# Reordering the setup ahead of a 512-step recurrence on one core

## The chip, the cores and the metric

The kernel runs on one NeuronCore of a Trainium2 chip. The metric is device time of one execution in microseconds (us). Before the change three runs gave a median of 1273.86 us, from 1273.16 to 1276.39.

## What is computed

Two layers over `x` of shape 32 x 512 x 512 (batch, sequence, features), each added to its input:

```python
# layer 0: a linear map, scaled per batch row
ys = y / sqrt(512)
d = rsqrt(einsum('bi,io->bo', ys * ys, weight * weight) + 1e-8)
x = x + einsum('bsi,io->bso', x * ys[:, None, :], weight) * d[:, None, :]
# layer 1: a recurrence over the sequence, h0 = y (the same conditioning input)
xw = einsum('ntd,dh->nth', x, Wx) + b
h_t = tanh(xw_t + h_{t-1} @ Wh)
x = x + hs
```

## The kernel before

The 512 steps are cut into 32 blocks of 16 steps (`STEPS`). Features lie on the 128 partitions in four chunks (`FC`), and a block has 512 columns, 16 steps by 32 batch rows. Five engines run their own programs and are tied by semaphores. The pipeline has three stages: in the steps of block i the kernel does the recurrence of block i, both matrix products of block i+1, and the loading, turning and scaling of block i+2. `run_blocks` therefore starts at block -2. Blocks -2 and -1 have no recurrence and are the setup. The order of small work inside a block is written by hand in tables by step (L170 to L177), which the change leaves alone.

The products have almost fp32 accuracy: each fp32 operand is split into a high part and a low part (the rest), and three matmuls are summed (`product`, L638). The names end in `_hi` and `_lo`. ScalarE makes the high parts (`xs_high` L519, `x1_high` L526, the weights in its setup, L552 and L563), and VectorE or GpSimd subtract to make the low parts (`xs_low` L242, `x1_low`, `wx_low`). The recurrence uses fp16 pairs: `Wh` is scaled by a power of two found from its largest magnitude and split in `wh_hi`, `wh_lo`; the state is in `h_parts`.

The setup, in the order of each engine's queue:

- **SyncE** loads cond, w0, x of block 0, wx, wh, four DMAs each (L209 to L215), then x of blocks 1 and 2 as the row buffer comes free.
- **TensorE** runs dummy matmuls on zeros (`warm_up`, L601), the 32 small matmuls for the variance (`setup_variance`, L617), more dummy matmuls, then in block -1 the eight units of layer 0 for block 0 (`layer0_unit`, L648: six matmuls each) and the eight units of layer 1 (`layer1_unit`, L661), with the 16 small products of `Wh` with h0 (`setup_recurrence`, L627) between them.
- **VectorE** turns cond, squares three chunks of w0, makes two low parts, turns and scales x (`setup_first_products`, L329), computes d (`setup_d`, L375) and the largest magnitude of `Wh` in each partition (`setup_wh_max`, L345), runs `first_block` (L390): scale layer 0's result (`scale_out`), turn block 1's x (`turn_in`), low parts, and in `setup_wh` (L354) the scaling and the split of `Wh`.
- **GpSimd** squares one chunk, makes low parts, and takes the maximum over the partitions (`partition_all_reduce`, L277). In block -1 it runs for each of the four chunks `x1_sum` (L248: layer 0's result plus x) and then `scale_in` (L236: block 1's x times y), and after them four `xs_low`.
- **ScalarE** makes high parts of w0, x, wx, puts `Wh` into a buffer in another column order (`wh_cols`, L566), loads the table of tanh, and runs `x1_high`, `xs_high` for block 1, and `xw_out` (L533: the product plus the bias).

The first step of the recurrence has a zero state on TensorE; the product with h0 is added to `xw` by L415 instead. TensorE starts block 0 behind `wh_ready` (L715), and VectorE's first operation of it behind `xw_ready` (L485).

## Time and profile before

| | |
|---|---|
| median of the runs | 1273.86 us |
| the profiled execution, its own time | 1276.19 us |
| its span in the trace | 1274.1 us |
| TensorE busy (PE) | 1252.0 us, 98% |
| VectorE (DVE), ScalarE (ACT), GpSimd (POOL) busy | 977.8, 570.1, 654.0 us |
| chain that ended last | PE 96%, DVE 2%, issue 1%, POOL 1% |

PE is TensorE's matmuls and PEld its weight loads. The chain that ended last is followed back from the last instruction: at each step to what released it. "issue" in it is time in which the engine waited for nothing that the profile shows. The span starts with the first instruction, so a start time in a row says how far into the execution it stands.

### The profile page before, as it was taken

The page shows a single profiled execution, that of the slowest core. Times are in us where ns is not written, and L with a number is a line of the kernel's source. Part 1 is how long each engine was busy: PE and PEld are TensorE (multiplying, and loading weights), DVE is VectorE, ACT ScalarE, POOL GpSimd, SP SyncE. Part 2 cuts the span into 40 slices and gives each one's busy share as a digit, 9 for nine tenths or more (in the row PEclk, how much of TensorE's full clock was granted, in tenths as well). Part 3 has the DMA queues.
Part 4 walks back from the last instruction along what each step waited for, and adds up shares of the span by engine and source line. Part 5 has one row for each costly group of instructions (what it writes and reads, how often), then busy time and mean ns, then how long its engine had stood idle before and what let it go on. Part 6 is the DMA issues. An engine that isn't in the chain of part 4 may idle for free.

```text
span 1274.1 us, 49061 instructions
## 1 busy us (share of the span) xinstructions
PE 1252.0 (98%) x19692; PEld 1016.2 (80%) x19692; DVE 977.8 (77%) x4775; ACT 570.1 (45%) x2449; POOL 654.0 (51%) x513
## 2 busy tenths in 40 slices
PE   9699999999999999999999999999999999999997
PEld 7588888888888888888888888888888888888875
DVE  7677777787777787777778777778777777877766
ACT  3134444444444444444444444444444444444432
POOL 4644555654555565455465555556545556555410
PEclk9699999999999999999999999999999999999999
DMA  8103322212322321232331232232133223123112
GB/s 167 33 3 68 68 52 68 65 28 63 68 57 64 69 48 39 68 68 52 69 68 25 62 69 56 64 68 50 37 68 68 52 69 68 33 55 68 26 28 51
DMA packets 139939, 73.46 MB, mean 58 GB/s; under 512 B 6976, under 2 KB 138176, under 8 KB 139712
## 3 DMA queue, kind: packets, MB, share of 16 engines
q1 hardware_dynamic: 139136, 70.35, 24.8%
q8 instruction: 153, 2.51, 0.8%
q14 instruction: 74, 0.61, 0.2%
q10 hardware_dynamic: 576, 0.00, 0.0%
HBM read 36.77 MB, written 33.55 MB: 55 GB/s over the span
## 4 chain that ended last, share of the span: by engine, by line
PE 96%; DVE 2%; issue 1%; POOL 1%; DMA 0%; SPq 0%; ACT 0%; POOLq 0%; DVEq 0%
PE mm_ps L643 21%; PE rec_ps L703 19%; PE mm_ps L645 18%; PE mm_ps L644 18%; PE rec_ps L684 17%; PE mm_ps L615 1%; DMA w_raw<-in_L_cond_weight_dram 0%; PE h_ps L634 0%; POOL x L251 0%; DVE x L333 0%; DVE xs L342 0%; POOL xs L239 0%; DVE x_t L421 0%; DVE wh_max L348 0%; DVE w_lo L337 0%
## 5 line engine op out<-in xcount | busy, mean ns | idle before, releaser
L541 ACT ACTIVATE h_parts<-pre 128x64 f16<-128x64 f32 x1024 | 254.9, 249 | 644.0 <-DVE pre L459 644.0
L452 DVE SCALAR_TENSOR_TENSOR pre_hi<-rec_ps,wh_down,xw 128x64 f32<-128x64 f32 x1024 | 243.9, 280 | 198.6 <-PE rec_ps L703 196.1
L684 PEld LDWEIGHTS rec_ps<-h_parts,wh_lo 128*128 128x128 f16 x8192 | 239.6, 96 | 138.9 <-issue 130.9
L703 PE MATMUL rec_ps<-h_parts,wh_hi 128*128 128x64 f16 x8192 | 323.8, 192 | 0.3 <-DVE lo_max L467 0.2
L251 POOL TENSOR_TENSOR x<-zd,x_t 128x512 f32<-128x512 f32 x128 | 164.3, 1283 | 287.5 <-DVE zd L430 280.3
L684 PE MATMUL rec_ps<-h_parts,wh_lo 128*128 128x32 f16 x8192 | 290.9, 177 | 0.8 <-ACT xw L536 0.8
L703 PEld LDWEIGHTS rec_ps<-h_parts,wh_hi 128*128 128x128 f16 x8192 | 271.3, 97 | 2.3 <-DVE lo_max L467 0.3
L467 DVE CUSTOM_DVE_ANT_1 h_parts<-h_ps,h_parts 128x64 f16<-128x64 f32 x1024 | 204.2, 214 | 67.5 <-ACT h_ps L542 56.0
L459 DVE SCALAR_TENSOR_TENSOR pre<-rec_ps,wh_down_lo,pre_hi 128x64 f32<-128x64 f32 x1024 | 239.2, 275 | 0.0
L643 PE MATMUL mm_ps<-x_hi,wx_lo 128*128 128x512 f32 x512 | 223.5, 437 | 10.3 <-DVE wx_lo L400 8.9
L256 POOL TENSOR_TENSOR x_lo<-x,x_hi 128x512 fp32r<-128x512 f32 x124 | 159.7, 1288 | 138.9 <-ACT x_hi L531 138.9
L643 PE MATMUL mm_ps<-xs_hi,w_lo 128*128 128x512 f32 x512 | 221.4, 432 | 0.3 <-DVE xs_lo L381 0.3
L542 ACT ACTIVATE h_ps<-pre 128x64 f32<-128x64 f32 x1024 | 214.4, 209 | 0.0
L245 POOL TENSOR_TENSOR xs_lo<-xs,xs_hi 128x512 fp32r<-128x512 f32 x127 | 169.3, 1335 | 76.1 <-ACT xs_hi L524 76.1
L645 PE MATMUL mm_ps<-x_lo,wx_hi 128*128 128x512 f32 x512 | 203.0, 396 | 0.0
L645 PE MATMUL mm_ps<-xs_lo,w_hi 128*128 128x512 f32 x512 | 201.6, 394 | 0.0
L644 PE MATMUL mm_ps<-x_hi,wx_hi 128*128 128x512 f32 x512 | 201.2, 393 | 0.0
L644 PE MATMUL mm_ps<-xs_hi,w_hi 128*128 128x512 f32 x512 | 199.8, 390 | 0.0
L239 POOL TENSOR_TENSOR xs<-x_t,ys_t 128x512 f32<-128x512 f32 x124 | 160.7, 1296 | 47.4 <-DVE x_t L421 47.4
L643 PEld LDWEIGHTS mm_ps<-x_hi,wx_lo 128*128 128x128 f32 x512 | 97.7, 191 | 22.6 <-DVE wx_lo L400 9.4
L645 PEld LDWEIGHTS mm_ps<-x_lo,wx_hi 128*128 128x128 f32 x512 | 96.9, 189 | 21.6
L645 PEld LDWEIGHTS mm_ps<-xs_lo,w_hi 128*128 128x128 f32 x512 | 96.0, 188 | 21.3
(64 smaller groups left out, 1126.8 us busy)
## 6 DMA issues: line engine op xcount, KB each, us to landing
x_rows<-in_x_dram SPq DMA_DIRECT2D x128, 256.0 KB, 5.2
out_dram<-y_rows SPq DMA_DIRECT2D x256, 128.0 KB, 3.0
w_raw<-in_L_cond_weight_dram SPq DMA_DIRECT2D x4, 256.0 KB, 4.5
wx_raw<-in_L_cond_Wx_dram SPq DMA_DIRECT2D x4, 256.0 KB, 8.5
wh_raw<-in_L_cond_Wh_dram SPq DMA_DIRECT2D x4, 256.0 KB, 10.6
bias_t<-in_L_cond_b_dram ACTq DMA_DIRECT2D x4, 0.5 KB, 2.0
cond_rows<-in_cond_dram SPq DMA_DIRECT2D x4, 16.0 KB, 1.7
```

Source lines behind the costliest of these rows:

```text
L245: g.tensor_tensor(xs_lo[:, :, cols], xs_columns(grp), xs_hi[:, :, cols].bitcast(FP32), ALU.subtract).then_inc(xs_lo_ready, 1)
L251: g.tensor_tensor(x1[:, par, m, :], zd[:, m % 2, :], x_t[:, par, m].rearrange("p t b -> p (t b)"), ALU.add).then_inc(x1_ready, 1)
L452: v.scalar_tensor_tensor(out=pre_hi[:, HALVES[half]], in0=rec_ps[half][:, :, 0, 0:B], scalar=wh_down[:], in1=xw[:, par, HALVES[half], s * ...
L459: v.scalar_tensor_tensor(out=pre[:, HALVES[half]], in0=rec_ps[half][:, :, 1, 0:B], scalar=wh_down_lo[:], in1=pre_hi[:, HALVES[half]], op0= ...
L467: v.tensor_tensor_reduce(out=h_parts[:, HALVES[half], 1, :], in0=h_ps[:, HALVES[half], s % (2 * GROUP), :], in1=h_parts[:, HALVES[half], 0 ...
L541: a.activation(h_parts[:, HALVES[half], 0, :], pre[:, HALVES[half]], ACT.Tanh).then_inc(h_hi_ready[half], 1)
L542: a.activation(h_ps[:, HALVES[half], s % (2 * GROUP), :], pre[:, HALVES[half]], ACT.Tanh).then_inc(h_ready[half], 1)
L643: mm(mm_ps[m][:], w_l[:, k, cols(m)], v_h[:, k, :], start=(k == 0), stop=False)
L644: mm(mm_ps[m][:], w_h[:, k, cols(m)], v_h[:, k, :], start=False, stop=False)
L645: last = mm(mm_ps[m][:], w_h[:, k, cols(m)], v_l[:, k, :], start=False, stop=(k == FC - 1))
L684: mm(rec_ps[half][:, m % 2, 1, 0:B], wh_lo[:, k, cols(m)], h_parts[:, k, 0, :], start=(m % 2 == 0 and k == 0), stop=False, skip_group_chec ...
L703: last = mm(rec_ps[half][:, m % 2, :, 0:B], wh_hi[:, k, cols(m)], h_parts[:, k, :, :], start=False, stop=(m % 2 == 1 and k == FC - 1), ski ...
```

## The change

Only the setup is rewritten. The loads on SyncE are now x of block 0 in two halves of eight steps, w0 in two halves of its contraction, wh, wx; cond is loaded by ScalarE's queue ahead of the bias. TensorE's warm-up is twelve turns in one piece; layer 0 of block 0 runs contraction half 0 for all four output chunks and then half 1, with the variance and one new matmul behind the first two. That matmul multiplies a matrix of ones by the per-partition maxima (of `Wh` and of cond), so that every partition has their sum, which bounds the maximum; `partition_all_reduce` goes. h0 is split into an fp16 pair in `h_parts` and goes through the ordinary first step, so `setup_recurrence`, its evacuation and L415 go. The squares of w0 and the scaling and split of `Wh` move to ScalarE in pieces of one chunk, with the subtraction on VectorE. Block 1's x is turned at the end of `first_block`. Cut to its core:

```diff
@@ sync
-            for q in range(NQ):
-                sp.dma_start(cond_rows[quarter(q)], cond_quarters[q]).then_inc(cond_in, 16)
-            load_weight(w0_raw, w0, w0_in)
-            load(0)
+            load_first()      # 2 halves x 4 DMAs: x_first_half, x_loaded
+            load_w0()         # 2 halves x 4 DMAs: w0_in[0], w0_in[1]
+            load_weight(wh_raw, wh, wh_in)
             load_weight(wx_raw, wx, wx_in)
-            load_weight(wh_raw, wh, wh_in)
@@ gpsimd
                 if i_is(i, -2):
-                    (square of w0 chunk 0; w0_lo chunks 2, 3)
                     for grp in range(NG - 1):
                         xs_low(0, grp)
                     (wx_lo chunks 0, 1)
-                    pool.wait_ge(max_ready, 1)
-                    g.partition_all_reduce(wh_max_all[:], wh_max[:], P, bass.bass_isa.ReduceOp.max).then_inc(max_all_ready, 1)
                     return
                 if i_is(i, -1):
                     for m in range(FC):
                         x1_sum(0, m, 1 - par)
-                        scale_in(1, m, par)
-                    for grp in range(NG):
-                        xs_low(1, grp)
+                    scale_in(1, 0, par)
+                    for grp in range(1, NG):
+                        scale_in(1, grp, par)
+                        xs_low(1, grp - 1)
+                    xs_low(1, NG - 1)
@@ vector
+            v.tensor_reduce(maxima[:, 1:2], cond_t[:].rearrange("p c b -> p (c b)"), AX.X, ALU.max, ...)
+            # block -2: turn and scale x group by group, then
+                w0_low(0)
+                (xs_lo of the last group)
+                for k in range(1, FC):
+                    w0_low(k)
+            # block -1: setup_wh_max, d_var, then
+            def setup_scales():
+                dve.wait_ge(max_summed, 1)
+                link(v.tensor_copy(max_sums[:], max_ps))
+                link(v.tensor_single_scalar(exps[:], max_sums[:].bitcast(I32), 23, op=ALU.logical_shift_right))
+                link(v.tensor_scalar(exps[:], exps[:], 32.0, None, ALU.max))
+                v.tensor_scalar(exps_up[:], exps[:], -1.0, 268.0, ALU.mult, ALU.add)
+                link(v.tensor_scalar(exps_down[:], exps[:], -14.0, None, ALU.add))
+                v.tensor_single_scalar(ups[:].bitcast(I32), exps_up[:], 23, op=ALU.logical_shift_left).then_inc(ups_ready, 1)
+                link(v.tensor_single_scalar(downs[:].bitcast(I32), exps_down[:], 23, op=ALU.logical_shift_left))
+                link(v.tensor_scalar(downs_lo[:], downs[:], 1.0 / LO, None, ALU.mult))
+            def setup_first_state():
+                dve.wait_ge(ups_ready, 1)
+                link(v.tensor_scalar(cond_up_t[:], cond_t[:], cond_up, None, ALU.mult))
+                link(v.tensor_copy(h_parts[:, :, 0, :], cond_up_t[:]))
+                v.tensor_tensor(first_down[:], wh_down, downs[:, 1:2], ALU.mult)
+                link(v.tensor_tensor(first_down_lo[:], wh_down_lo, downs[:, 1:2], ALU.mult))
+                v.tensor_tensor_reduce(out=h_parts[:, :, 1, :], in0=cond_up_t[:], in1=h_parts[:, :, 0, :], scale=LO, ...
+                                       ).then_inc(h_hi_ready[0], 1)
@@ vector, first_block
-                for m in range(FC):
-                    scale_out(0, m)
-                    turn_in(1, m, 1)
-                    if m:
-                        x1_low(m - 1)
-                    if m < 2:
-                        wx_low(m + 2)
-                x1_low(FC - 1)
-                setup_wh()
-                dve.wait_ge(xw_ready, FC)
-                dve.wait_ge(first_done, FC)
-                link(v.tensor_tensor(xw[:, 0, :, 0:B], setup_ps, xw[:, 0, :, 0:B], ALU.add))
+                scale_out(0, 0)
+                wx_low(2)
+                scale_out(0, 1)
+                setup_first_state()
+                x1_low(0)
+                scale_out(0, 2)
+                x1_low(1)
+                scale_out(0, 3)
+                wx_low(3)
+                x1_low(2)
+                x1_low(3)
+                for k in range(FC):
+                    turn_in(1, k, 1)
+                    wh_difference(k)
@@ scalar, block -2
+                    for grp in range(NG - 1):
+                        xs_high(0, grp)
+                    act.wait_ge(w0_in[0], NQ * 16)
+                    w0_high(0)
+                    xs_high(0, NG - 1)
+                    w0_high(1)
+                    act.wait_ge(w0_in[1], NQ * 16)
+                    for k in (2, 3):
+                        w0_high(k)
+                    for k in range(FC):
+                        a.activation(part_chunks(w_sq, k), raw_chunks(w0_raw, k), ACT.Square).then_inc(w_sq_ready, 1)
@@ scalar, block -1 (after d_root, wx_hi and the load of the tanh table)
-                    (wh_cols before the table; x1_high(0, 0..3))
+                    act.wait_ge(wh_in, NQ * 16)
+                    act.wait_ge(ups_ready, 1)
+                    wh_scaled(0)
+                    wh_scaled(1)
+                    x1_high(0, 0, 0)
+                    wh_scaled(2)
+                    wh_scaled(3)
+                    x1_high(0, 1, 0)
+                    wh_high(0)
+                    wh_high(1)
+                    x1_high(0, 2, 0)
+                    wh_high(2)
+                    x1_high(0, 3, 0)
+                    wh_high(3)
                     for grp in range(NG):
                         xs_high(1, grp)
+                        act.wait_ge(wh_diff_ready, grp + 1)
+                        a.activation(wh_lo[:, grp, :], wh_diff[:, grp, :], ACT.Copy, scale=LO).then_inc(wh_ready, 1)
                     for m in range(FC):
                         xw_out(0, m, 0)
@@ tensor
                 if i_is(i, -2):
-                    warm_up(9)
-                    setup_variance()
-                    warm_up(5)
-                    pe.wait_ge(w0_ready, FC)
+                    warm_up(12)
+                    first_layer0()
+                    return
+                if i_is(i, -1):
+                    first_layer1()
+                    return
                 if i_is(i, 0):
-                    pe.wait_ge(wh_ready, 1)
+                    pe.wait_ge(wh_ready, FC)
+            def setup_max_sums():
+                pe.wait_ge(ones_ready, 1)
+                pe.wait_ge(max_ready, 2)
+                mm(max_ps, ones[:], maxima[:], start=True, stop=True).then_inc(max_summed, 1)
+            def first_layer0():
+                pe.wait_ge(xs_hi_ready, NG)
+                pe.wait_ge(xs_lo_ready, NG)
+                for half in range(2):
+                    pe.wait_ge(w0_ready, 2 * half + 2)
+                    for m in range(FC):
+                        last = product(m, half, w0_hi, w0_lo, xs_hi, xs_lo)
+                        if half:
+                            last.then_inc(z_done, 1)
+                        elif m == 1:
+                            setup_variance()
+                            setup_max_sums()
```

The operations of the 512 steps, their order and their waits stay as they are; only the first step reads its own scale (`first_down`), and `wh_down` and `wh_down_lo` are columns of two-column tiles.

## Rows read from the trace of the kernel before

**Rows 1.** The page: busy time of each engine, its share and instruction counts.
```profile
PE 1252.0 (98%) x19692; PEld 1016.2 (80%) x19692; DVE 977.8 (77%) x4775; ACT 570.1 (45%) x2449; POOL 654.0 (51%) x513
```
**Rows 2.** The chain that ended last, from 28 to 39 us: start, length, what.
```profile
28.82 2.43 issue
31.24 0.38 POOL wh_max_all L277
31.69 7.09 issue
```
**Rows 3.** Timeline of TensorE and VectorE: start, length, line, operation, count, idle before.
```profile
1.11 10.58 PE L609 MATMUL mm_ps<-h_parts 128*128 128x256 f16 x72 [1.11 <-DVE h_parts L322]
13.44 4.11 PE L623 MATMUL h_ps<-ys_sq,x 128*128 128x32 f32 x32 [1.76 <-DVE x L333]
...
23.45 0.47 PE L643 MATMUL mm_ps<-xs_hi,w_lo 128*128 128x512 f32 x1 [0.26 <-DVE xs_lo L381]
...
34.20 0.39 PE L645 MATMUL mm_ps<-xs_lo,w_hi 128*128 128x512 f32 x1
...
43.54 0.79 PE L643 MATMUL mm_ps<-x_hi,wx_lo 128*128 128x512 f32 x1 [8.94 <-DVE wx_lo L400]
...
65.65 0.56 PE L684 MATMUL rec_ps<-h_parts,wh_lo 128*128 128x32 f16 x16
...
66.89 0.48 DVE L452 SCALAR_TENSOR_TENSOR pre_hi<-rec_ps,wh_down,xw 128x64 f32<-128x64 f32 x2
...
68.00 0.57 PE L684 MATMUL rec_ps<-h_parts,wh_lo 128*128 128x32 f16 x16
```
**Rows 4.** Busy time by stretch; the number after POOL is the clock.
```profile
17.00:19.00 2.00, 2.00 (x11) 1.56 (x11) 1.93 (x4) 1.21 (x2) 1.34 (x1) 0.50 1.08 226
...
36.00:38.00 2.00, 0.00 (x0) 0.00 (x0) 0.00 (x0) 0.00 (x0) 0.00 (x0) 0.77 0.00 0
...
56.00:58.00 2.00, 2.00 (x11) 1.83 (x10) 2.00 (x1) 0.00 (x0) 2.00 (x2) 0.61 0.00 0
```
**Rows 5.** Timeline of the loads, and landing times of the four wh loads.
```profile
9.49 2.19 ACT L552 ACTIVATE w_hi<-w_raw 128x512 fp32r<-128x512 f32 x4 [4.44 <-DMA w_raw<-in_L_cond_weight_dram]
...
10.68 1.86 SPq L192 DMA_DIRECT2D wh_raw<-in_L_cond_Wh_dram  x4
```
**Rows 6.** The view of the tile wh_raw, its DMAs.
```profile
DMA to landing us min/median/max: 9.6/10.6/11.7
```
**Rows 7.** Timeline of VectorE and ScalarE in the setup: prices of single operations.
```profile
15.49 0.70 DVE L421 STREAM_TRANSPOSE x_t<-x_rows 128x512 f32<-128x512 f32 x1
...
23.23 0.94 DVE L384 RECIPROCAL d_inv<-d_root 128x128 f32<-128x128 f32 x1
...
26.19 0.29 DVE L388 TENSOR_TENSOR d_t<-d_var,d_inv 128x128 f32<-128x128 f32 x1
26.52 2.29 DVE L348 TENSOR_REDUCE wh_max<-wh_raw 128x1 f32<-128x2048 f32 x1
...
26.67 1.28 ACT L569 ACT_TABLE_LOAD   x1
...
50.92 0.14 DVE L359 TENSOR_SCALAR exps<-wh_max_all 128x1 int32<-128x1 int32 x1
...
53.26 2.17 DVE L371 CAST wh_hi<-w_raw 128x2048 f16<-128x2048 f32 x1
...
65.84 0.69 ACT L536 ACTIVATE xw<-mm_ps,bias_t 128x512 f32<-128x512 f32 x1 [0.67 <-PE mm_ps L645]
```
**Rows 8.** Timeline of VectorE and GpSimd: the same operations alone and side by side.
```profile
29.95 0.65 DVE L400 TENSOR_TENSOR wx_lo<-wx_raw,wx_hi 128x512 fp32r<-128x512 f32 x1
...
38.78 1.25 POOL L251 TENSOR_TENSOR x<-zd,x_t 128x512 f32<-128x512 f32 x1 [7.16 <-issue]
...
41.23 1.70 POOL L251 TENSOR_TENSOR x<-zd,x_t 128x512 f32<-128x512 f32 x1
41.74 1.74 DVE L400 TENSOR_TENSOR wx_lo<-wx_raw,wx_hi 128x512 fp32r<-128x512 f32 x1
```

More of the change, by code:

```diff
@@ L207, in store, with load_first, load_w0 @@
                                  ).then_inc(stored[pair], 16)
-            cond_quarters = cond.rearrange("b (q n) -> q b n", q=NQ)
-            for q in range(NQ):
-                sp.dma_start(cond_rows[quarter(q)], cond_quarters[q]).then_inc(cond_in, 16)
-            load_weight(w0_raw, w0, w0_in)
-            load(0)
+            def load_first():
+                for half, landed in enumerate((x_first_half, x_loaded)):
+                    ts = slice(half * PAIR, (half + 1) * PAIR)
+                    for q in range(NQ):
+                        sp.dma_start(x_rows[quarter(q), ts].rearrange("p t c f -> p t (c f)"),
+                                     x_blocks[0, q][:, ts]).then_inc(landed, 16)
+            def load_w0():
+                rows = w0.rearrange("(q c f) n -> q f c n", q=NQ, c=FC)
+                for half in range(2):
+                    for q in range(NQ):
+                        sp.dma_start(w0_raw[quarter(q), HALVES[half]], rows[q][:, HALVES[half]]).then_inc(w0_in[half], 16)
+            load_first()
+            load_w0()
+            load_weight(wh_raw, wh, wh_in)
             load_weight(wx_raw, wx, wx_in)
-            load_weight(wh_raw, wh, wh_in)
             def block_body(i, load_next):
@@ L304, in block_body @@
                     xs_low(i + 2, 3)
-            pool.wait_ge(ys_sq_ready, 1)
+            g.memset(ones[:], 1.0).then_inc(ones_ready, 1)
             run_blocks(block_body)
@@ L476, in block_body @@
                 if i_is(i, -1):
+                    setup_wh_max()
+                    dve.wait_ge(var_done, 1)
+                    v.tensor_scalar(d_var[:], setup_ps, EPS, None, ALU.add).then_inc(d_var_ready, 1)
+                    setup_scales()
                     setup_d()
-                    setup_wh_max()
                     first_block()
@@ L549, in block_body, with w0_high @@
                     a.activation(table_warm[:], ys_sq[:, :, 0], ACT.Sqrt)
-                    act.wait_ge(w0_in, NQ * 16)
+                    def w0_high(k):
+                        a.activation(part_chunks(w0_hi, k), raw_chunks(w0_raw, k), ACT.Copy).then_inc(w0_hi_ready, 1)
+                    for grp in range(NG - 1):
[7 more added lines that the diff above has]
+                        w0_high(k)
                     for k in range(FC):
-                        a.activation(part_chunks(w0_hi, k), raw_chunks(w0_raw, k), ACT.Copy).then_inc(w0_hi_ready, 1)
-                    for grp in range(NG):
-                        xs_high(0, grp)
+                        a.activation(part_chunks(w_sq, k), raw_chunks(w0_raw, k), ACT.Square).then_inc(w_sq_ready, 1)
                     return
@@ L588, in _ @@
             with nc.allow_non_contiguous_dma(reason="512 values of the bias, once"):
+                cond_quarters = cond.rearrange("b (q n) -> q b n", q=NQ)
+                for q in range(NQ):
+                    act.dma_start(cond_rows[q * SQ:(q + 1) * SQ], cond_quarters[q]).then_inc(cond_in, 16)
                 bias_quarters = bias.rearrange("(q c f) -> q f c", q=NQ, c=FC)
@@ L625, in setup_variance, with first_layer1 @@
                 last.then_inc(var_done, 1)
-            def setup_recurrence(m):
-                if m == 0:
-                    pe.wait_ge(wh_cols_ready, FC)
-                    pe.wait_ge(d_var_ready, 1)
-                for k in range(FC):
-                    last = mm(setup_ps[:, m, :], wh_cols[:, k, cols(m)], cond_t[:, k, :],
-                              start=(k == 0), stop=(k == FC - 1))
-                last.then_inc(first_done, 1)
+            def setup_max_sums():
[5 more added lines that the diff above has]
+                pe.wait_ge(xs_lo_ready, NG)
+                for half in range(2):
+                    pe.wait_ge(w0_ready, 2 * half + 2)
[6 more added lines that the diff above has]
+                            setup_max_sums()
+            def first_layer1():
+                pe.wait_ge(wx_ready[0], 2)
+                for u in range(len(LAYER1_UNITS)):
+                    if LAYER1_UNITS[u] == (0, 1):
+                        pe.wait_ge(wx_ready[1], 2)
+                    layer1_unit(0, u)
             def product(m, half, w_h, w_l, v_h, v_l, before_chunk=None):
@@ L729, in block_body @@
                         layer1_unit(i + 1, s - STEPS // 2)
-                    if i_is(i, -1) and STEPS // 2 <= s < STEPS // 2 + FC:
-                        setup_recurrence(s - STEPS // 2)
             run_blocks(block_body)
```

120 lines of the change are left out of this document (57 added, 63 removed).

## The prediction

> **What bounds the kernel now.** The page first: TensorE is busy 98% of the span [rows 1], so in the steady part its work is the time. No instruction of the steps changes, so the whole change must be found ahead of the first step. The timeline of TensorE gives that stage its ends: the first matmuls of step 0 start at 65.65 us and those of step 1 at 68.00 [rows 3]. From step 1 on both kernels do the same, so I predict one number: when step 1 starts. What it moves by, the end moves by.
>
> Next I read the chain of waits up to 65 us. The reader should see two pieces called "issue" round the all-reduce over partitions on GpSimd [rows 2]: 2.43 us before it, 0.38 for itself, 7.09 after. From the end of the maximum on VectorE (28.82) to GpSimd's next work (38.78) pass 9.96 us. GpSimd's `x1_sum` feeds `x1_high`, `x1_low` and layer 1, so TensorE, done with layer 0 at 34.59, idles until 43.54, 8.9 us [rows 3]. The view by stretches shows what follows [rows 4]: the clock falls within 36 to 38 us (mean 0.77) and is back only within 56 to 58 (mean 0.61), so that layer 1 ran mostly at half rate, and took 22 us against layer 0's 11.1 (23.45 to 34.59 for 48 matmuls, 0.232 each).
>
> Last, the prices. A subtraction of 128x512 on VectorE takes 0.65 us and a sum on GpSimd 1.25, each alone; side by side they show 1.74 and 1.70 [rows 8]. The starts explain it: VectorE's at 41.74 ends at 43.48, 0.55 after GpSimd's that ends at 42.93. One waits for the other to end, so a GpSimd operation met by one with two inputs in SBUF costs it some 0.45 us more, and VectorE up to a whole GpSimd operation.
>
> **The change, as a timetable.** I carry each engine forward in its new order with these prices. *Loads.* w0 (1 MB, second in the queue after cond's four issues) is in at 9.46 [rows 5]; wh, the fourth MB, lands 11.7 us after an issue of about 12.1, so at 23.8 [rows 5, 6]: 4.8 us per MB. Cond's issues leave this queue, some 1.8 us, so the new order lands x at 7.7 (its first half at 5.3), w0 at 12.5 (10.1), wh at 17.2, wx at 22.0. Cond on ScalarE's queue costs four issues of 0.46 there, ahead of the bias and the table load; ScalarE is then free at 6, before its first data. SyncE's load of block 1 queues behind wx and lands near 27; it is wanted at 35.5 only, so I cost it nothing.
>
> *To layer 0.* VectorE has ys at 5.4, then four groups of turning (0.70) and scaling (0.65 like any such operation) at 1.35 each [rows 7, 8], the last two 0.35 longer beside GpSimd's `xs_low`: done at 11.4. ScalarE's fourth `xs_high` ends at 12.1, `w0_high` of chunks 0 and 1 by 12.7, the last `xs_lo` at 13.2, `w0_low(1)` at 13.8, all four at 15.0. TensorE has twelve warm-up turns: nine took 10.58 [rows 3], so twelve take 14.1 and end at 15.2. The dummies, not the data, set the start: 15.3 against 23.45.
>
> *Layer 0.* Twelve matmuls of 0.23 to 18.1. The squares on ScalarE (four of 0.55, the pace of `w_hi` [rows 5]) end at 15.8 and are hidden by these. The variance, 4.11 us in rows 3 with some of it at half clock, is taken as 3.4: 21.5. The new matmul needs the maxima of wh: 17.2 plus 2.29 [rows 7] is 19.5, hidden by the variance by 2 us. If wh lands more than 2 us late, TensorE stalls here for the difference. No small fp32 matmul by ones stands in the trace: it costs at least 0.1 (a variance matmul) and at most a 512-column one with its lead-in, 0.47; I take 0.1, its nearest. Then 36 matmuls: the four chunks are done at 25.7, 27.1, 28.4, 29.8. That is 5 us sooner than 34.59, not 8, as the variance now stands inside.
>
> *d and the scales on VectorE.* d_var at 21.8, then the copy from PSUM and seven small operations (0.14 each [rows 7], up to 0.2 with the hop to the next): 23.2. d itself took 3.25 from 23.23 to 26.48 [rows 7], beside GpSimd's `wx_lo` as it will be again: d_t at 26.5. The links stand ahead of d_t, so they cost 1.4 on the path, and the first product waits 0.8 for it.
>
> *The middle.* `first_block` from 26.5: four `scale_out` of 0.65, two `wx_low` and four `x1_low` of 0.65, the first state (three operations of 128x128 at 0.29 and two tiny ones, some 1.1 with their links). Bare sum 7.6. Two meetings with GpSimd's `x1_sum` and one wait for the last `x1_high` add 1.4: 35.5. GpSimd starts `x1_sum` at 27.1 where it started at 38.78, and is done at 34.3. ScalarE: root, `wx_high` to 24.3, table 1.28 [rows 7], then twelve pieces for `Wh` at 0.55 to 0.6, put in the waits between `x1_high`. TensorE gets layer 1's first chunk at 30.6, its last at 35.5, and at full clock ends at 42.3.
>
> *What is late next.* Block 1's x is turned only from 35.5. Then VectorE does turn and difference four times, and GpSimd `scale_in`, `scale_in`, `xs_low`, `scale_in`, `xs_low`, `scale_in`, `xs_low`, `xs_low`: six operations up to the last `scale_in`, 7.5 us plus four meetings at 0.45, from 36.7 (the first difference takes the port first): 45.5 with little left over for waiting. ScalarE's last `xs_high` ends at 46.1 and the last `wh_lo`, behind it in the queue, at 46.7. Step 0 needs that. The four `xw_out` queue behind it as well, though their data were there from 42.3; at 0.6 to 0.69 each [rows 7] they end at 49.1. Only then may VectorE start step 0's `pre_high`, and TensorE's step 1 comes 1.11 us after that (66.89 to 68.00 [rows 3]): 50.2. The last `xs_low`, 48.0, and one unit of layer 0 to 49.4 hide under it. So at full clock step 1 moves from 68.0 to 50.2: 17.8 us. `setup_recurrence` and L415, gone, are inside this.
>
> *The clock.* TensorE waits from 42.3 to 46.7 for `wh_ready`, then does a dense step. 8.9 us of idling brought a fall 2 to 3 us after it began, and it was back some 8 us after TensorE was dense again; a gap of 1.76 us with the variance behind it also ended in half clock, over 17 to 19 us [rows 3, 4]. So I expect half clock from about 44 to 52. Work at half clock costs half its length again: from 46.7 to 53, less 1 us that is waiting anyway, 2.5 us; and 0.5 for a short fall round the variance. Bounds: nothing to 4.5. **Sum:** 17.8 - 2.5 - 0.5 = 14.8; semaphore hops that I rounded off take another 0.3: 14.5. The sum is made against the profiled execution (1276.19, its span 1274.1): 1261.7. The runs' median is 2.33 below that execution, so against it: 1273.86 - 14.5 = 1259.4.
>
> The skill speaks against the change in one place. The Trainium skill (GPSIMD Engine Reference, Engine selection) sends a reduction over partitions to GpSimd. Here its own place in the chain was 9.96 us [rows 2], and a bound by ones on TensorE is hidden, so the trace disagrees for a 128x1 tile. The same page (Instruction dispatch) says that the first call of newly loaded code pays about 6 us without a visible instruction; by that figure 6 of the 7.09 us are code loading, by the row all 7.09 go.
>
> **The rivals.** *The clock holds* (chance 0.20): small matmuls or a shorter wait keep it at full rate. Saved 17.5, 1256.4. For it: the wait is half of the one before. *TensorE binds in the middle* (0.13): the fall comes already round 31 to 34 us, where layer 1 waits chunk by chunk, and 30 of its matmuls run at half rate: 7 us more, layer 1 ends at 49 and the rest at 52 to 53, saved 11.5 with what follows, 1262.4. For it: before, layer 1 was in just that state. *ScalarE binds* (0.12): each `x1_high` sits behind two pieces for `Wh`, 1.1 us, and if the sums are ready first each of the four delays the chain: 4.4 us, saved 10 to 11, 1263.4. Against it: by my timetable GpSimd's sums come later than ScalarE is free. The Trainium skill (ScalarE: Activation LUTs, Rules for kernel authors) has plain multiplies on VectorE, which is this rival's ground. A price for 2048 columns is 2.17 to fp16 on VectorE and 2.19 in four pieces on ScalarE [rows 5, 7], no difference in length, only in queue. *The 7.09 us do not go* (0.03): the change does not do what it says; the gap belongs to GpSimd's next code, not to the all-reduce, and comes before the new `x1_sum`. Saved 14.5 - 7 = 7.5, 1266.4. *Slower* (0.05 with its weaker form): the recurrence starts with TensorE at half rate and cannot leave it, since its steps are mostly small matmuls. A step is 2.35 us at full rate (68.00 less 65.65 [rows 3]); each us at half costs 0.5, so from 35 us of it the 17.8 are gone, and 40 give 1276. Against it: in rows 4 the clock came back while the mix was much the same. 0.02 of this ends within 0.3%, 0.03 beyond it.
>
> **How the numbers follow.** My forecast has 0.47. About 0.3% (3.8 us) is what a measurement of this kernel can tell from no change. All cases but the last save more: faster 0.95, same 0.02, slower 0.03. The range reaches over the clock that holds and the two rivals that bind, with their errors: 1254.0 to 1266.0; outside are the last two and a little of each end.
>
> **What would show it.** In the profile after: no row of L277, `x1_sum` of block 0 at 27 us; layer 0 starting at 15 with the warm-up just ended; d_t at 26.5; the last `wh_lo` after the last `xs_high` of block 1, near 46.7, and four `xw_out` in a row behind it; step 1 at 50 to 52; a granted clock of 0.5 in the stretch from 44 to 52. Wrong would be: a gap of 7 us on GpSimd still there, TensorE waiting for `max_ready`, layer 1 running on when `wh_lo` is long done, or step rows that are longer than 2.35 us.

## The result, and the profile after

The changed kernel took 1271.74 us (median of 14 runs, 1270.72 to 1273.19) beside 1273.95 for the kernel before (14 runs, 1273.16 to 1279.31): a ratio of 0.997, 95% interval 0.9961 to 0.998. So 2.2 us were saved where 14.5 had been forecast, and 1271.7 lies outside the range that was given. The profiled execution took 1271.72 us, its span is 1269.9 (1274.1 before).

The first thing to ask is whether the setup or the steps differ from the forecast. The timeline of TensorE answers it, with VectorE's row of step 0 between (start, length, line, operation, count, idle before; the changed kernel's line numbers):

```profile
1.12 13.15 PE L672 MATMUL mm_ps<-h_parts 128*128 128x256 f16 x96 [1.12 <-DVE h_parts L335]
16.05 0.47 PE L724 MATMUL mm_ps<-xs_hi,w_lo 128*128 128x512 f32 x1 [1.78 <-DVE w_lo L346]
...
18.94 3.65 PE L686 MATMUL h_ps<-ys_sq,x 128*128 128x32 f32 x32
22.43 0.36 PE L695 MATMUL rec_ps<-maxima,ones 128*128 128x2 f32 x2
...
32.47 0.40 PE L726 MATMUL mm_ps<-xs_lo,w_hi 128*128 128x512 f32 x1
...
45.49 0.40 PE L726 MATMUL mm_ps<-x_lo,wx_hi 128*128 128x512 f32 x1
50.31 0.58 PE L765 MATMUL rec_ps<-h_parts,wh_lo 128*128 128x32 f16 x16 [4.42 <-ACT wh_lo L633]
...
52.60 0.47 DVE L477 SCALAR_TENSOR_TENSOR pre_hi<-rec_ps,first_down,xw 128x64 f32<-128x64 f32 x2 [7.10 <-ACT xw L566]
...
54.23 0.57 PE L765 MATMUL rec_ps<-h_parts,wh_lo 128*128 128x32 f16 x16
...
1192.26 0.57 PE L765 MATMUL rec_ps<-h_parts,wh_lo 128*128 128x32 f16 x16
```

Step 1 starts at 54.23 us; before it was 68.00 [rows 3]. The setup did give 13.77 us, close to the 14.5. The last row is step 481. The same row of the kernel before:

```profile
1196.17 0.56 PE L684 MATMUL rec_ps<-h_parts,wh_lo 128*128 128x32 f16 x16
```

Of the 13.77 us only 1196.17 - 1192.26 = 3.91 are left at that point, while the steps between have the same instructions in both kernels. Divided by 480 steps: (1196.17 - 68.00) / 480 = 2.3504 us per step before, (1192.26 - 54.23) / 480 = 2.3709 after. **Each step is 20.5 ns longer**, 0.9%, and over the whole steady part that is 10 us. The span tells the same: from step 1 to the end are 1206.1 us before (1274.1 - 68.0) and 1215.7 after (1269.9 - 54.23).

Where in the step? The page cannot show it at a glance: TensorE is busy 98% [rows 1] and 99%.

```profile
PE 1253.0 (99%) x19646; PEld 1010.0 (80%) x19646; DVE 967.8 (76%) x4781; ACT 576.1 (45%) x2461; POOL 645.8 (51%) x510
```

The clock is no answer either. In the middle of both kernels (busy PE, PEld, DVE, ACT, POOL, then the granted clock, DMA share and GB/s; the kernel before first) it is 1.00:

```profile
300.00:600.00 300.00, 299.98 (x4861) 243.71 (x4860) 234.21 (x1182) 139.90 (x608) 161.93 (x128) 1.00 0.26 58
...
300.00:600.00 300.00, 299.98 (x4812) 242.03 (x4810) 231.90 (x1170) 138.33 (x603) 160.36 (x127) 1.00 0.27 58
```

TensorE's busy time rose by 1.0 us in spite of 46 fewer matmuls and less half clock in the setup. The groups by line and shape say which ones grew (busy us, mean ns of one). Before:

```profile
L703 PE MATMUL rec_ps<-h_parts,wh_hi 128*128 128x64 f16 x8192 | 323.8, 192 | 0.3 <-DVE lo_max L467 0.2
...
L643 PE MATMUL mm_ps<-xs_hi,w_lo 128*128 128x512 f32 x512 | 221.4, 432 | 0.3 <-DVE xs_lo L381 0.3
...
L645 PE MATMUL mm_ps<-xs_lo,w_hi 128*128 128x512 f32 x512 | 201.6, 394 | 0.0
...
L644 PE MATMUL mm_ps<-xs_hi,w_hi 128*128 128x512 f32 x512 | 199.8, 390 | 0.0
```

After:

```profile
L784 PE MATMUL rec_ps<-h_parts,wh_hi 128*128 128x64 f16 x8192 | 323.4, 193 | 0.0
...
L724 PE MATMUL mm_ps<-xs_hi,w_lo 128*128 128x512 f32 x512 | 223.8, 437 | 1.8 <-DVE w_lo L346 1.8
...
L726 PE MATMUL mm_ps<-xs_lo,w_hi 128*128 128x512 f32 x512 | 204.4, 399 | 0.0
L725 PE MATMUL mm_ps<-xs_hi,w_hi 128*128 128x512 f32 x512 | 203.6, 398 | 0.0
```

The small fp16 matmuls of the recurrence did not change. Of the 128x512 products, six in a step, those of layer 0 shown here are 5 to 8 ns longer each; the means of layer 1 can't be compared like this, as before the change they hold matmuls of the setup at half clock. No wait stands in front of them. What the change did to these matmuls is to move their operands. The new setup tiles (`ones`, `cond_up_t` and the small ones) are allocated ahead of `x_rows`, each rounded up to 32 bytes per partition, and push everything behind them by 1184 bytes, which is 9 x 128 + 32. `xs_hi`, `xs_lo`, `x1_hi` and `x1_lo`, the operands that TensorE streams, started at multiples of 128 bytes before and start 32 bytes past one now; so do `xw`, `h_parts` and others. The weights `w0_hi`, `w0_lo`, `wx_hi` and `wx_lo` stand ahead of the new tiles and have not moved.

The setup itself, by stretches of the changed kernel (us, busy PE, PEld, DVE, ACT, POOL, then the granted clock):

```profile
24.00:26.00 2.00, 2.00 (x6) 1.58 (x5) 1.90 (x4) 1.98 (x4) 1.93 (x2) 0.50 1.19 188
...
36.00:50.00 14.00, 9.89 (x43) 7.52 (x41) 9.21 (x11) 6.64 (x12) 11.91 (x9) 1.00 0.31 62
...
52.00:54.00 2.00, 2.00 (x6) 1.43 (x5) 1.00 (x5) 1.23 (x5) 0.00 (x0) 0.50 0.00 0
```

and by the chain that ended last, which now runs through cond, VectorE and GpSimd where it ran through the all-reduce [rows 2]:

```profile
2.14 3.69 DMA cond_rows<-in_cond_dram
...
31.33 1.23 DVE h_parts L392
...
34.43 3.38 POOL x L272 x2
...
39.88 3.36 POOL xs L260 x2
...
47.86 1.23 POOL xs L260
49.09 0.02 issue
49.11 0.63 ACT xs_hi L554
49.74 0.53 ACT wh_lo L633
```

No 7 us of GpSimd are missing in it.

### The profile page after: what moved, and what is told of

Its sections match the earlier page's. It is cut to its first block, busy times and chain, and to the rows that moved or that the text cites. A ratio compares the mean times of both kernels' runs of the same rounds, so it can differ in the third digit from the quotient of the medians.

```text
span 1269.9 us, 48982 instructions
## 1 busy us (share of the span) xinstructions
PE 1253.0 (99%) x19646; PEld 1010.0 (80%) x19646; DVE 967.8 (76%) x4781; ACT 576.1 (45%) x2461; POOL 645.8 (51%) x510
## 4 chain that ended last, share of the span: by engine, by line
PE 96%; DVE 1%; POOL 1%; DMA 0%; ACT 0%; issue 0%; ACTq 0%; DVEq 0%
PE mm_ps L724 22%; PE rec_ps L784 19%; PE mm_ps L726 19%; PE mm_ps L725 19%; PE rec_ps L765 17%; PE mm_ps L678 1%; POOL xs L260 0%; DMA cond_rows<-in_cond_dram 0%; PE h_ps L686 0%; DVE xs L358 0%; POOL x L272 0%; DVE x_t L446 0%; POOL xs_lo L266 0%; DVE w_lo L346 0%; DVE zd L455 0%
## 5 line engine op out<-in xcount | busy, mean ns | idle before, releaser
L477 DVE SCALAR_TENSOR_TENSOR pre_hi<-rec_ps,downs,xw 128x64 f32<-128x64 f32 x1022 | 242.9, 279 | 210.8 <-PE rec_ps L784 210.0
L485 DVE SCALAR_TENSOR_TENSOR pre<-rec_ps,downs_lo,pre_hi 128x64 f32<-128x64 f32 x1022 | 238.2, 274 | 0.0
L266 POOL TENSOR_TENSOR xs_lo<-xs,xs_hi 128x512 fp32r<-128x512 f32 x127 | 165.7, 1306 | 82.7 <-ACT xs_hi L554 82.7
L726 PE MATMUL mm_ps<-xs_lo,w_hi 128*128 128x512 f32 x512 | 204.4, 399 | 0.0
L725 PE MATMUL mm_ps<-xs_hi,w_hi 128*128 128x512 f32 x512 | 203.6, 398 | 0.0
L724 PEld LDWEIGHTS mm_ps<-xs_hi,w_lo 128*128 128x128 f32 x512 | 97.5, 190 | 14.3 <-issue 2.0
```

The costliest lines, as they stand in the source:

```text
L266: g.tensor_tensor(xs_lo[:, :, cols], xs_columns(grp), xs_hi[:, :, cols].bitcast(FP32), ALU.subtract).then_inc(xs_lo_ready, 1)
L477: v.scalar_tensor_tensor(out=pre_hi[:, HALVES[half]], in0=rec_ps[half][:, :, 0, 0:B], scalar=first_down[:] if i_is(n, 0) else wh_down, in1 ...
L485: v.scalar_tensor_tensor(out=pre[:, HALVES[half]], in0=rec_ps[half][:, :, 1, 0:B], scalar=first_down_lo[:] if i_is(n, 0) else wh_down_lo, ...
L724: mm(mm_ps[m][:], w_l[:, k, cols(m)], v_h[:, k, :], start=(k == 0), stop=False)
L725: mm(mm_ps[m][:], w_h[:, k, cols(m)], v_h[:, k, :], start=False, stop=False)
L726: last = mm(mm_ps[m][:], w_h[:, k, cols(m)], v_l[:, k, :], start=False, stop=(k == FC - 1))
```

## The experiments

In each, "us per step" is the start of step 481 less the start of step 1, over 480, in the profiled execution; times are medians, ratios are to the kernel before, run on the same chip (its medians there were 1275.4 to 1276.6). A pad of [P, 8] floats is 32 bytes per partition.

**1. Only the addresses of the changed kernel.** One unused tile behind `table_warm`; nothing else is touched.

```diff
+        pad = sb("pad", [P, 8])     # after_pad32;  [P, 24] in after_pad96
```

> The kernel after, with an unused tile of 32 bytes per partition placed ahead of x_rows, so that xs_hi, xs_lo, x1_hi, x1_lo, h_parts and all later tiles start on a multiple of 64 bytes again (they stand 32 bytes past one in the kernel after). Theory A, address: the product matmuls go back from a spacing of 231 to 235 ns to one of 227 to 231, some 3.3 ns for each of 6 per step, 20 ns per step, 10 us in all: 1262 us, 10 below the kernel after. Theory B, the instruction stream or other state of the new program: nothing changes, 1271.7. Theory C, another chip or execution: steps in both kernels of this call are alike, so the kernel before shows the same spacing as this one.

> The same with 96 bytes, so that the tiles start on a multiple of 128 bytes, as in the kernel before. A: 1262 us, and if only multiples of 128 count, the one with 32 bytes stays at 1271.7 and this one alone is faster. B: 1271.7.

| kernel | streamed tiles start at (mod 128) | us | ratio, 95% | us per step |
|---|---|---|---|---|
| changed kernel | 32 | 1271.74 | 0.9961 to 0.998 | 2.3709 |
| after_pad32 | 64 | 1268.66 | 0.9922 to 0.9965 | 2.3648 |
| after_pad96 | 0 | 1260.62 | 0.9858 to 0.9896 | 2.3491 |

With 96 bytes of nothing the changed kernel goes 11 us faster and its step is as short as the one before the change. With 32 bytes neither forecast held: 1268.66 is not 1262 and not 1271.7, and 14 of the 20 ns are still there. The products of after_pad96 in the view of groups:

```profile
L725 PE MATMUL mm_ps<-xs_hi,w_lo 128*128 128x512 f32 x512 | 223.0, 436 | 2.6 <-DVE w_lo L347 2.4
...
L727 PE MATMUL mm_ps<-xs_lo,w_hi 128*128 128x512 f32 x512 | 203.0, 397 | 0.0
...
L726 PE MATMUL mm_ps<-xs_hi,w_hi 128*128 128x512 f32 x512 | 201.2, 393 | 0.0
```

All three are shorter again, 393 for 398 ns in the last. Their lengths are modelled ends; what counts is the start of one product to the start of the next, 246.5 ns in the mean from step 1 to step 481 before the change, 250.1 with it and 246.5 with the pad. How exact the time per step is can be seen from the seven traces with the operands placed as in the kernel before or in after_pad96: 2.3488 to 2.3505 us.

**2. Only the addresses of the kernel before.** The same pad behind `table_warm` of the kernel before.

```diff
+        pad = sb("pad", [P, 8])     # before_pad32;  [P, 16] in before_pad64
```

> The kernel before with an unused tile of 32 bytes per partition ahead of x_rows: the moving operands then stand 32 bytes past a multiple of 64. A: the product matmuls slow down by some 3.3 ns each, 1274 + 10 = 1284 us. B and C: 1274, no change.

> The kernel before with 64 bytes ahead of x_rows: a multiple of 64, not of 128. A with 64 as the unit: 1274, no change. A with 128 as the unit: 1284 like the one with 32. B and C: 1274.

before_pad32: 1284.59 us, ratio 1.0077 (1.0047 to 1.0107), 2.3673 us per step. before_pad64: 1280.24, 1.0034 (1.0017 to 1.0051), 2.3593. The forecast of 1284 held for 32 bytes; with 64 the step is 9 ns longer, where the two forecasts were nothing and as much as with 32 (17). So most of the change's loss (17 of 20 ns) can be made in the old kernel with an unused tile, and after_pad96 takes it away with all of the changed code in place: that code has no part in it.

**3. Which tiles.** Pads of 32 and 96 bytes round a group of tiles move this group by 32 bytes, and everything behind it by 128.

```diff
+        pad_a = sb("pad_a", [P, 8])
         xs_hi, xs_lo = (sb(n, [P, FC, COLS], FP32R) for n in ("xs_hi", "xs_lo"))
+        pad_b = sb("pad_b", [P, 24])
```

and so round `x1_hi, x1_lo` (before_moving32); round `w0_hi, w0_lo, wx_hi, wx_lo` instead (before_weights32); round all eight (before_both32; before_both64 with [P, 16] on each side). In the changed kernel, pads of 96 and 32 bytes round the four streamed tiles bring them back to multiples of 128 (after_streamed_aligned), `x1_hi` and `x1_lo` 128 bytes further on than in after_pad96.

> The kernel before with only xs_hi, xs_lo, x1_hi and x1_lo, the operands that the product matmuls stream, moved to 32 bytes past a multiple of 128; every other tile stays on one. Theory M (the address of the streamed operand counts): most of the 17 ns per step that before_pad32 showed, 8 us in all, about 1282. Theory W (the weights' address counts) and theory V (it is the vector engines' or the state's tiles): no change, 1274 to 1276.

> The kernel before with only w0_hi, w0_lo, wx_hi and wx_lo, the operands that are loaded as weights, moved by 32 bytes. M: no change. W: slower by the same or more, although these tiles did not move in the change.

> The kernel before with both kinds of operand of the product matmuls, the streamed one and the weights, 32 bytes past a multiple of 128. If the costs add: 17.5 + 24.9 ns per step, 42, that is 21 us, 1296. If they overlap (one slow read hides the other): as the weights alone, 25 ns, 1287. If only their distance from each other counts: no change, 1275.

> The kernel before with the streamed operands and the weights both 64 bytes past a multiple of 128, all other tiles where they were. If only the distance of the two operands' starts counts, this is as the kernel before: 2.350 to 2.351 us per step and a ratio of 1.000. If each start counts by itself, the streamed ones at 64 cost some 9 ns per step (before_pad64) and the weights at 64 as much or more: 2.36 to 2.37 us, ratio 1.004 to 1.008. The case of both at 32 left 7 ns, so I lean to a small loss: 2.353 to 2.358.

> The changed kernel with only xs_hi, xs_lo, x1_hi and x1_lo moved by 96 bytes, to starts that are multiples of 128; x, x_t, xw, pre, h_parts and the rest stay 32 bytes past one. If the four streamed tiles carry the loss: 2.349 to 2.351 us per step, 1260 to 1262 us, as with everything aligned. If the other shifted tiles (h_parts for TensorE, xw and pre for VectorE) carry a part: between 2.350 and 2.371 us per step, 1262 to 1272 us.

| kernel | streamed, weights (mod 128) | us | ratio, 95% | us per step |
|---|---|---|---|---|
| kernel before | 0, 0 | | | 2.3504 |
| before_moving32 | 32, 0 | 1285.40 | 1.0047 to 1.0093 | 2.3679 |
| before_weights32 | 0, 32 | 1287.11 | 1.0074 to 1.0131 | 2.3752 |
| before_both32 | 32, 32 | 1278.59 | 1.0016 to 1.0045 | 2.3575 |
| before_both64 | 64, 64 | 1279.00 | 1.0014 to 1.005 | 2.3573 |
| after_streamed_aligned | 0, 0 | 1263.59 | 0.9882 to 0.9927 | 2.3531 |

What follows. Either operand alone at +32 costs 17 to 25 ns per step; both at +32, or both at +64, cost 7. The two prices do not add (42) and do not cancel (0).

These means hide something that the traces show. The first eight steps of a block hold the products of layer 0 (`xs_hi`, `xs_lo` with `w0_hi`, `w0_lo`), the last eight those of layer 1 (`x1_hi`, `x1_lo` with `wx_hi`, `wx_lo`), and since each group of pads moved all that lies behind it by 128 bytes, the two layers of one kernel can stand differently. Starts of steps 96, 104 and 112 of before_both64:

```profile
292.31 0.56 PE L690 MATMUL rec_ps<-h_parts,wh_lo 128*128 128x32 f16 x16
...
311.18 0.57 PE L690 MATMUL rec_ps<-h_parts,wh_lo 128*128 128x32 f16 x16
...
329.92 0.56 PE L690 MATMUL rec_ps<-h_parts,wh_lo 128*128 128x32 f16 x16
```

Eight steps with layer 0 take 18.87 us, eight with layer 1 18.74. Steps 464, 472 and 480 of after_streamed_aligned:

```profile
1145.22 0.56 PE L769 MATMUL rec_ps<-h_parts,wh_lo 128*128 128x32 f16 x16
...
1163.88 0.57 PE L769 MATMUL rec_ps<-h_parts,wh_lo 128*128 128x32 f16 x16
...
1182.77 0.56 PE L769 MATMUL rec_ps<-h_parts,wh_lo 128*128 128x32 f16 x16
```

Here they take 18.66 and 18.89. The table has the median over blocks 1 to 29 of each trace, beside the distance of the two starts (streamed tile less weights, worked out from the tile sizes in the kernels; mod 256 is the rest after division by 256):

| kernel | distance mod 256, layer 0 / layer 1 | us for eight steps, layer 0 / layer 1 |
|---|---|---|
| kernel before, after_pad96 | 0 / 0 | 18.75 / 18.75 |
| before_both64 | 128 / 0 | 18.87 / 18.74 |
| before_both32 | 128 / 0 | 18.83 / 18.79 |
| after_streamed_aligned | 0 / 128 | 18.67 / 18.88 |
| before_pad64 | 64 / 64 | 18.83 / 18.83 |
| after_pad32 | 192 / 192 | 18.88 / 18.88 |
| before_moving32 | 32 / 160 | 18.89 / 18.91 |
| before_pad32 | 32 / 32 | 18.93 / 18.93 |
| changed kernel | 160 / 160 | 18.93 / 18.93 |
| before_weights32 | 96 / 96 | 18.96 / 18.96 |

Where the streamed tile and the weights start a multiple of 256 bytes apart, eight steps take 18.67 to 18.79 us; at every other distance they take 18.83 to 18.96. Starts past a multiple of 128 cost little or nothing by themselves: with both at +64 layer 1 is as fast as before, with both at +32 it is 5 ns per step slower. So the 7 ns of the two kernels with both operands moved are a mean of a layer 0 that pays 11 to 16 ns per step and a layer 1 that hardly does. For before_both64 the forecast of 2.353 to 2.358 us per step came in (2.3573), but by this mean and not by a small loss everywhere.

Three things stay open. The distance was read from the traces afterwards; no run was made to test it. It is not the whole rule: layer 0 has the same two starts in after_pad96 and after_streamed_aligned and takes 18.75 and 18.67, so other tiles count too, there to the good. So the share of the four streamed tiles in the loss can't be told from after_streamed_aligned's 2.3531, the mean of one half that is faster than in after_pad96 and one that still pays. And what collides inside the memory or TensorE the rows don't show.

**4. What in the setup saved the time.** Two kernels put the all-reduce to the question. before_max_by_matmul is the kernel before with the reduction alone replaced, the new tiles last in memory:

```diff
-                    pool.wait_ge(max_ready, 1)
-                    g.partition_all_reduce(wh_max_all[:], wh_max[:], P, ...ReduceOp.max)
...
+                        pe.wait_ge(max_ready, 1)
+                        mm(max_ps, ones[:], maxima[:], start=True, stop=True)
```

> The kernel before with one part of the change alone: the all-reduce over partitions on GpSimd replaced by one matmul of ones with the maxima behind layer 0 (the new tiles lie behind all others, so no address moves). Theory G (the all-reduce and the 7 us behind it hold GpSimd, and with it the chain): x1_sum of block 0 starts at 29.5 us where it started at 38.8, TensorE idles no 9 us and keeps its clock in layer 1, and step 1 starts 12 to 14 us earlier, at about 55: 1261, as much as the whole change brought. Theory R (the gap belongs to GpSimd's next code): the gap of 7 us stays, 2 to 3 us saved, 1271.

It took 1263.67 us, ratio 0.9909 (0.9888 to 0.993), at 2.3498 us per step. GpSimd and TensorE in its timeline:

```profile
29.96 1.29 POOL L254 TENSOR_TENSOR x<-zd,x_t 128x512 f32<-128x512 f32 x1 [4.30 <-DVE zd L435]
...
56.22 0.57 PE L689 MATMUL rec_ps<-h_parts,wh_lo 128*128 128x32 f16 x16
```

The first sum is at 29.96 where it was at 38.78 [rows 8], and step 1 at 56.22 instead of 68.00: 11.8 of the 13.8 us come from this one edit, and the medians say the same (1275.67 and 1263.67). Theory R is out. The rest of the rebuilt setup is worth little: 2.0 us by the changed kernel's step 1, 0.6 by that of after_pad96 (55.65).

after_all_reduce is after_pad96 with the all-reduce back on GpSimd, but where the new order would put it: behind `xs_low` and ahead of `wx_low`, in a stretch where GpSimd has nothing to do.

```diff
+                        if k == 0:
+                            pool.wait_ge(max_ready, 2)
+                            g.partition_all_reduce(max_all[:], maxima[:], P, ...ReduceOp.max)
...
-                            setup_max_sums()
```

> The kernel after with 96 bytes of padding and the all-reduce over partitions on GpSimd put back in the place of the matmul of ones, behind xs_low of block 0 and ahead of wx_low. If all 10 us were the price of it wherever it stands, 10 us above after_pad96, 1270. By the profile, GpSimd idles from 14 to 24 us there and again from 27 to 31, so the 10 us from 20.9 run to 31 and only wx_lo and x1_sum behind them are late: x1_sum of block 0 at 33.3 against 30.85, 2.5 to 3.5 us in all, 1264.

```profile
20.13 0.37 POOL L292 PARTITION_ALL_REDUCE max_all<-maxima  x1 [5.94 <-DVE maxima L377]
27.75 2.83 POOL L294 TENSOR_TENSOR wx_lo<-wx_raw,wx_hi 128x512 fp32r<-128x512 f32 x2 [7.25 <-issue]
30.54 2.49 POOL L274 TENSOR_TENSOR x<-zd,x_t 128x512 f32<-128x512 f32 x2
...
26.88 0.69 DVE L462 TENSOR_TENSOR zd<-mm_ps,d_t 128x512 f32<-128x512 f32 x1 [0.53 <-PE mm_ps L732]
```

The 7.25 us behind it are there again, so they do belong to the all-reduce, but the kernel took 1260.95 us (ratio 0.9868 to 0.9911) beside 1260.62 for after_pad96. The expected 2.5 to 3.5 us did not show. `wx_lo` on GpSimd comes 3.6 us later (27.75; 24.15 in after_pad96), and the first `x1_sum` starts at 30.54, 3 us after its `zd` was there (26.88 and 0.69). But the two traces can't be set against each other for it. In this execution layer 0 ran at full clock, in that of after_pad96 TensorE had a granted clock of 0.71 from 20 to 24 us and 0.55 from 24 to 29, and the first `zd` came only at 30.08. So a price of up to some 3 us may be covered there. Of the medians, 0.3 us apart over four runs each, it can be said that the price is far below the 12 us of the old place: where an all-reduce stands decides its price, more than its being there. The Trainium skill (GPSIMD Engine Reference, Instruction dispatch) has the first call of freshly loaded code at about 6 us; these rows show 7.09 [rows 2] and 7.25 behind it, and the measurement decides. That this time is code loading no run shows.

**5. Towards a faster version.** All three start from after_pad96.

```diff
 best1, VectorE and GpSimd: block 1's first turns ahead of the last of block 0
+                turn_in(1, 0, 1)
+                turn_in(1, 1, 1)
 best1, ScalarE: wh_lo of a chunk ahead of the next xs_high; two xw_out ahead of the last xs_high
 best2: setup_first_state() ahead of the first scale_out; two xw_out ahead of the last xs_high
 best3: best2, and TensorE kept at work behind layer 1
+                    for k in range(12):
+                        mm(rec_ps[1][:]..., wx_hi[:, k % FC, 0:P], x1_hi[:, k % FC, :], start=True, stop=True)
```

> The kernel after with 96 bytes of padding and another order at the end of the setup: the first two groups of block 1 are turned before scale_out, scale_in of the first group runs between the sums, wh_lo does not wait for xs_high of the last group, and two xw_out go ahead of it. If the tail is the chain over GpSimd's scale_in and xs_low, as the profile after shows, TensorE is the bound again: step 0 starts at 46, step 1 at 48 to 49 against 54.2: 5 to 6 us below after_pad96, at about 1255. If something else holds it (the clock, the loads of block 1), 0 to 2 us.

> The kernel after with 96 bytes of padding and two moves: the first state is made before the first scale_out, where VectorE waits 1.2 us for TensorE, and not behind the second, and two of the four xw_out go ahead of the last xs_high on ScalarE. Theory Q (the tail is a chain of queues, VectorE to GpSimd to ScalarE): the chain starts 2 us earlier and the xw_out end 1.2 us sooner, step 1 at 52 against 55.65, 3 us below after_pad96, 1257 to 1258. Theory T (TensorE with its clock holds it): within 1 us of after_pad96.

> best2 with twelve dummy matmuls behind layer 1 of block 0, in the 4.6 us in which TensorE waits for wh_ready. Theory K (that wait costs the clock of steps 0 and 1): no half clock in the stretch from 50 to 57, 1 to 2 us below best2. If the clock does not fall or the dummies run over, the same or slower by 1.

best1: 1261.14 us (0.9857 to 0.9904). best2: 1262.03 (0.9871 to 0.991). best3: 1259.79 (0.9863 to 0.9902; 1258.65 to 1261.94). None can be told from after_pad96's 1260.62 (1259.05 to 1262.34) by these runs. So the gains forecast for best1 (1255) and best2 (1257 to 1258) did not come. In best1 step 0 started at 49.45, but step 1 only at 55.15: the product of block 1, at 52.51, waited for the last `xs_low` (to 52.41), which the earlier turns had pushed behind other sums on GpSimd. In best2 step 0 came at 51.12 and step 1 at 55.14, 4.0 us for a step of 2.35, since the clock was at half:

```profile
50.00:56.00 6.00, 4.88 (x62) 3.98 (x63) 1.32 (x8) 2.88 (x8) 2.33 (x2) 0.52 0.27 47
```

best3 fills TensorE's wait with twelve 128x512 matmuls whose result nobody reads:

```profile
44.48 2.88 PE L801 MATMUL rec_ps<-x_hi,wx_hi 128*128 128x512 f32 x12
49.31 0.56 PE L769 MATMUL rec_ps<-h_parts,wh_lo 128*128 128x32 f16 x16 [1.95 <-ACT wh_lo L637]
...
52.11 0.56 PE L769 MATMUL rec_ps<-h_parts,wh_lo 128*128 128x32 f16 x16
```

The granted clock is 1.00 in every stretch from 22 to 60 us, step 0 takes 2.80, and step 1 is at 52.11, 3.0 sooner than in best2. Only 1.2 of these 3.0 can be the new matmuls' doing (4.0 less 2.8): step 0 starts 1.8 sooner for a reason that lies long before them. In best2's execution the clock was at half already for the first products of layer 0, and its variance starts at 20.52, best3's at 18.68. The profiled executions stand 3.9 us apart (1258.65 and 1262.53), the medians 2.2, with ranges that overlap. That the dummies hold the clock rests on more than this pair: the seven traces of the rebuilt setup without them, the changed kernel's and best1's among them, all fall to half clock between 50.2 and 52.6 us, best3 does not. best3 has the lowest median of all kernels run and is 1.2% faster than the kernel before.

## Why the prediction was wrong

**The step that failed** stands in the first paragraph: "From step 1 on both kernels do the same, so I predict one number: when step 1 starts. What it moves by, the end moves by." The instructions are the same; their time was not. The tiles' start addresses changed, the products took 3.6 ns more from start to start, and 10 of 13.8 us were given back in 510 steps. Experiments 1 and 2 show this from both sides: the loss goes with 96 bytes of padding, and most of it comes in the old kernel with 32. Experiment 3 points to the distance between a product's two operands as what counts most. With that term at zero, as in after_pad96, the time is 1260.62, within 1.2 us of the forecast and inside its range. The prediction's last paragraph did name the sign, "step rows that are longer than 2.35 us", but no rival carried it. The one rival that reached such times, *Slower*, did so by a TensorE that stays at half rate, and the granted clock is 1.00 through the steps. The Trainium skill (SBUF — State Buffer, Operand start alignment) asks that an operand start at a multiple of its element size, 4 bytes for these products, as a rule about what is legal and not about speed. All kernels of this study keep to it, and their steps differ by up to 26 ns.

**The setup, step by step.**

- *The all-reduce*: right. Its hole closed, and before_max_by_matmul shows 11.8 us from it alone.
- *The warm-up sets the start of layer 0*: wrong. It ended at 14.27 (15.2 forecast), and layer 0 waited 1.78 us for `w_lo`, to 16.05. cond was late (3.69 us for its last load; ys at 6.2 where the forecast had 5.4), and VectorE's first `w_lo` met GpSimd and took 1.76 for 0.65. In all 0.75 us late against 15.3.
- *The variance and the matmul by ones*: right in size. The variance took 3.65 in place of 3.4, the two matmuls by ones 0.36, and wh's maxima were not waited for.
- *The clock*: its sum was forecast as 2.5 round step 0 and 0.5 round the variance. The places were others: 0.50 in the stretch from 24 to 26, straight behind the variance, where seven matmuls come at 0.43 us each instead of 0.23, some 1.5 us on the chain; and 0.50 from 52 to 54. From step 0 to step 1 are 3.92 us, against 2.80 in best3: 1.1 us. So 2.6 for 3.0: that the sum fits is luck, since the forecast had half clock from 44 to 52 and the rows have 1.00 from 28 to 50.
- *The first state*: missed. Put at 1.1 us, it took 2.4, since its CAST waited for GpSimd: 1.22 us (31.33) for an operation that took 0.23 in best2, where it stands ahead of GpSimd's sum.
- *What is late next*: right in its order, late in its times. The last `wh_lo` stands behind the last `xs_high` of block 1 and sets step 0; four `xw_out` behind it set step 1. The chain's times are 3.5 us behind the forecast (step 0 at 50.31 for 46.7, `pre_high` at 52.60 for 49.1), about the sum of the points above: 0.75, 1.5 and 1.3. One sum in this step had a slip: 36.7 and 7.5 and four times 0.45 make 46.0 and not 45.5; the chain as it ran was that much shorter.
- *The rivals*: TensorE did not bind in the middle (clock 1.00 from 28 to 50), ScalarE did not either (it waits for GpSimd's sums ahead of three of the four `x1_high` and for GpSimd ahead of each `xs_high`), the 7 us did go, and step 1 on is at full clock.

Against 53.2 to 53.5 us that the terms gave for step 1 it came at 54.23. (The 50 to 52 in the prediction's list of signs do not follow from its own terms.)

## What to carry to other kernels

When a change adds or resizes a tile, compare the start addresses of the tiles that TensorE reads in the long loop before anything else, and above all the distance between the streamed tile and the weights: here a shift by 1184 bytes cost 10 us, more than two thirds of what a rebuilt setup had gained, and an unused tile of 96 bytes gave them back. A pad is itself a shift for all that lies behind it, so an experiment on one tile has to say where the others went. When time after a setup change is not where it should be, take the start of one and the same late step in both traces first: it splits setup from steady state in two rows. An operation with a long shadow behind it, as the all-reduce here, is cheap where its engine idles anyway; moving it may be enough.

## What the runs showed of the hardware

- Where the operands start counts for fp32r matmuls of 128x512: 246.5 ns from start to start in the kernel before and in after_pad96, where streamed tile and weights are a multiple of 256 bytes apart; 247.9 at a distance of 64 past such a multiple (before_pad64), 249.2 at 32 (before_pad32), 249.7 at 192 (after_pad32), 250.1 at 160 (changed kernel), 250.7 at 96 (before_weights32). The small fp16 matmuls showed none of it (mean length 192 and 193 ns).
- VectorE's operation on 128x2 columns can wait for GpSimd, which the 128x1 ones of the kernel before, 0.14 each [rows 7], had not shown. In after_pad96:

```profile
24.18 1.29 DVE L384 TENSOR_SCALAR ups<-exps_up 128x2 int32<-128x2 int32 x1
25.38 0.15 DVE L385 TENSOR_SCALAR downs<-exps_down 128x2 int32<-128x2 int32 x1
25.57 1.13 DVE L386 TENSOR_SCALAR downs_lo<-downs 128x2 f32<-128x2 f32 x1
```

  Step 1 of after_pad96 is at 55.65, 1.4 us later than in the changed kernel, and these two waits of over 1 us stand on its way to `d_t`, as does a granted clock of 0.71 from 20 to 24 us and 0.55 from 24 to 29. GpSimd's `wx_lo` runs there from 24.15. In the changed kernel the same three operations, at 0.16 to 0.17 each, all start before `wx_lo` does (24.07).
- A full-rate TensorE fell to half clock while it was busy without a gap, right behind 32 small fp32 matmuls of the variance (24 to 26 us of the changed kernel). It does not always: in after_all_reduce and best3, with almost the same matmuls up to there, the clock is 1.00 over this stretch, and what decides it was not found. With twelve idle-filling matmuls behind layer 1 it stayed at full rate through a wait of 1.95 us and step 0 (best3).
- The small loads of cond landed 3.3 us after their issue (median) on ScalarE's queue, beside the loads of x on SyncE's.
